# Weighting, summing and turning gathered corner rows: from VectorE to TensorE with diagonal blocks written by ScalarE

**Profiler page.** One profiled execution on the slowest core, in us unless ns is written; L12 is line 12 of the kernel. 1 busy time (PEld: TensorE's weight loads), 2 busy tenths in 40 slices (PEclk: granted clock), 3 DMA queues, 4 the chain that ended last, 5 costly groups with the idle time before them and its releaser, 6 DMA issues. The chain is left out here.

```text
span 7274.6 us, 89393 instructions
## 1 busy us (share of the span) xinstructions
PE 5761.8 (79%) x32962; PEld 2035.3 (28%) x32962; DVE 5787.2 (80%) x12358; ACT 5315.5 (73%) x3820; POOL 1442.7 (20%) x1695
## 2 busy tenths in 40 slices
PE   7888886788769998977777777887777787778787
PEld 3222222344324443422111222222222222222223
DVE  7888887676557765888777788989889898889996
ACT  3332322465545543589999999999999999999996
POOL 3444451000136654610000000000000000000002
PEclk8888887888879998989999999999999999999998
DMA  3111100101000000000000000000000000000000
GB/s 123 50 50 41 53 19 11 30 23 25 12 9 1 1 1 4 1 7 1 1 1 1 1 1 1 1 1 1 12 1 1 1 1 12 1 1 1 1 1 24
DMA packets 45167, 95.26 MB, mean 13 GB/s; under 512 B 7863, under 2 KB 9657, under 8 KB 43578
## 3 DMA queue, kind: packets, MB, share of 16 engines
q1 hardware_dynamic: 43834, 88.44, 3.7%
q0 software_dynamic: 896, 1.06, 0.1%
HBM read 39.14 MB, written 33.55 MB: 10 GB/s over the span
## 5 line engine op out<-in xcount | busy, mean ns | idle before, releaser
L2815 ACT ACTIVATE aa_tanh<-aa_tanh 128x4096 f32<-128x4096 f32 (+5 forms) x1120 | 3671.6, 3368 | 23.6 <-DVE aa_tanh L2995 23.3
L2995 DVE TENSOR_SCALAR aa_tanh<-aa_f_times,aa_g_bias 128x1024 f32<-128x1024 f32 (+18 forms) x5120 | 2986.3, 646 | 475.0 <-PE aa_scores L2861 468.4
L2861 PE MATMUL aa_scores<-aa_tanh,aa_w_spread 128*32 128x512 f32 (+8 forms) x18432 | 2168.4, 584 | 805.7 <-ACT aa_tanh L2815 801.3
L2861 PEld LDWEIGHTS aa_scores<-aa_tanh,aa_w_spread 128*32 128x32 f32 x18432 | 581.0, 112 | 2233.3 <-ACT aa_tanh L2815 1119.8
L2875 PE MATMUL aa_out_sum<-aa_weights,aa_normed 128*128 128x512 f32 (+3 forms) x1152 | 642.8, 642 | 59.6 <-DVE aa_weights L3004 56.9
L2783 POOL TENSOR_SCALAR aa_group_normed<-x_rows,norm_scale,aa_shift_plus 128x128 f32<-128x128 f32 x96 | 92.5, 975 | 2412.4 <-PE aa_turned L2902 1767.3
L860 PE MATMUL near_weights_spread<-near_tap_weights,near_spread_consts 36*64 36x512 f32 x3200 | 429.5, 648 | 66.1 <-DVE near_weighted L507 53.3
L2086 PE MATMUL qa_out<-qa_hidden_rows,qa_weights_in 128*128 128x512 f32 x1024 | 475.3, 607 | 0.0
L880 PE MATMUL near_out_sum<-near_weighted,near_w_out 128*128 128x512 f32 x576 | 359.1, 756 | 103.5 <-DVE near_weighted L507 103.5
L496 DVE TENSOR_TENSOR near_weights_spread<-near_weights_spread,near_values 128x1024 f32<-128x1024 f32 x256 | 314.0, 1227 | 124.1 <-PE near_weights_spread L860 123.6
L427 POOL TENSOR_TENSOR near_tap_weights<-near_hat_y_mask,near_hat_x 128x1024 f32<-128x1024 f32 x144 | 340.0, 2372 | 279.0 <-PE near_weights_spread L860 220.1
(11 more groups left out here) (433 smaller groups left out, 6772.3 us busy)
## 6 DMA issues: line engine op xcount, KB each, us to landing
near_offsets<-near_offset_staged SPq DMA_DIRECT2D x45, 512.0 KB, 3.0
l_taps<-l_scan_in_out SPq DMA_DIRECT2D x256, 64.0 KB, 2.0
x_rows<-in_x SPq DMA_DIRECT2D x4, 2048.0 KB, 15.1
near_offset_y<-near_offsets SPq DMA_DIRECT2D x15, 512.0 KB, 4.0
near_offset_x<-near_offsets SPq DMA_DIRECT2D x15, 512.0 KB, 4.5
near_mask<-near_offsets SPq DMA_DIRECT2D x15, 512.0 KB, 5.4
out_x<-x_rows SPq DMA_DIRECT2D x3, 2048.0 KB, 6.3
out_x<-x_rows SPq DMA_DIRECT2D x8, 256.0 KB, 2.0
```

Source lines behind the costliest of these rows:

```text
L2815: a.activation(TH[:, u % PLACES, 0:length], TH[:, u % PLACES, 0:length], ACT.Tanh).then_inc(th_ready, 1)
L2861: last = t.matmul(sp_[32 * q:32 * q + 32, n % 2, s:e], W2S[:, tt, :], TH[:, p, o + s:o + e], start=tt == 0, stop=tt == 3, tile_position=(0 ...
L2995: ins = v.tensor_scalar(TH[:, p, at[q]:at[q] + w - s], FR[:, m % 2, lo + s:CHUNK], GB[:, key:key + 1], None, ALU.add)
```

**Starting point.**

| what | before |
| --- | --- |
| time, median of three runs | 7276.88 us |
| profiled execution, its own time | 7276.4 us |
| span of the profiled execution | 7274.6 us |
| TensorE (PE) matmuls busy, share of the span | 79% |
| VectorE (DVE) busy | 80% |
| ScalarE (ACT) busy | 73% |
| GpSimd (POOL) busy | 20% |
| VectorE, from 420 to 640 us | 179.29 of 220 us busy |
| TensorE, from 420 to 640 us | 192.42 of 220 us busy |

**Reference program.**

```python
y0 = jnp.floor(sy)
x0 = jnp.floor(sx)
ty = sy - y0
tx = sx - x0
...
for dy, dx, wgt in ((0, 0, (1 - ty) * (1 - tx)), (0, 1, (1 - ty) * tx), (1, 0, ty * (1 - tx)), (1, 1, ty * tx)):
    iy, ix = (y0i + dy, x0i + dx)
    acc = acc + gather(iy, ix) * (wgt * valid(iy, ix))[..., None]
out = (acc * mask[..., None]).sum(axis=3)
out = out.reshape(N, P, C) @ w_out + b_out
```

**Change tried.** The sum of the weights, the four weighted rows' sum and the copy leave VectorE. ScalarE writes four diagonal blocks, each the identity scaled by one corner's weights. TensorE multiplies each corner's rows with its diagonal block and accumulates the four products in PSUM, which weights, sums and turns at once; four matmuls of a block of ones with the same diagonals spread the sum of the weights. Two of the diagonal blocks lie where the sum lay before, two in a free part of the same buffer.

```diff
-        GX, GT, VT = EVB[:, 4 * P:6 * P], EVB[:, 6 * P:8 * P], EVB[:, 8 * P:9 * P]
+        GT, VT = EVB[:, 6 * P:8 * P], EVB[:, 8 * P:9 * P]
+        DG, ONES = [EVB[:, i * P:(i + 1) * P] for i in (4, 5, 10, 11)], sb("ones", [P, P])
...
+            pool.memset(ONES[:, :], 1.0)
...
-                ev(v.tensor_reduce(WS[:, :], W4[:, :, :].rearrange("p y x -> p (y x)"), AX.X, ALU.add))
...
-            def gather_sum(b):
-
-                v.wait_ge(corners_in, (b + 1) * 4 * 16)
-                w = W4[:, :, :].rearrange("p y x -> p (y x)")
-                ev(v.tensor_scalar(GX[:, 0:P], XC[:, 0, :], w[:, 0:1], None, ALU.mult))
-                for c in range(1, 4):
-                    ev(v.scalar_tensor_tensor(GX[:, 0:P], XC[:, c, :], w[:, c:c + 1], GX[:, 0:P], ALU.mult, ALU.add))
-                v.tensor_copy(GX[:, P:2 * P], WS[:, :].to_broadcast([P, P])).then_inc(g_ready, 1)
...
-            CHAIN_FIRST = {9: rank_far, 12: select_far, 15: locate, 18: corners, 21: gather_sum, 24: event_values}
+            CHAIN_FIRST = {9: rank_far, 12: select_far, 15: locate, 18: corners, 24: event_values}
-            CHAIN_WITHIN = {1: locate, 7: corners, 13: gather_sum, 21: event_values}
+            CHAIN_WITHIN = {1: locate, 7: corners, 21: event_values}
...
+            def corner_diagonals(b):
+                a.wait_ge(corners_ready, 1 + b + 1)
+                if b:
+                    a.wait_ge(pp_ready, 1 + USE["c", b - 1, 2] + 1)
+                for c in range(4):
+                    last = a.activation(DG[c], C["ident"], ACT.Copy, scale=W4[:, c // 2, c % 2:c % 2 + 1])
+                last.then_inc(diag_ready, 1)
...
+                    if U % 4 == 0 and t == (19 if U == 0 else 9):
+                        corner_diagonals(U // 4)
...
             def chain_transpose(b):
-                t.wait_ge(g_ready, 1 + b + 1)
+                t.wait_ge(diag_ready, 1 + b + 1)
+                t.wait_ge(cleared, 1 + 4)
                 r = pair(("c", b, 2))
-                for h in range(2):
-                    last = t.matmul(wp[:, r, 0, h * P:(h + 1) * P], GX[:, h * P:(h + 1) * P], C["ident"], start=True, stop=True)
+                for c in range(4):
+                    t.matmul(wp[:, r, 0, P:2 * P], ONES[:, :], DG[c], start=c == 0, stop=c == 3)
+                t.wait_ge(corners_in, (b + 1) * 4 * 16)
+                for c in range(4):
+                    last = t.matmul(wp[:, r, 0, 0:P], XC[:, c, :], DG[c], start=c == 0, stop=c == 3)
                 last.then_inc(pp_ready, 1)
```

More of the change, by code:

```diff
@@ L206, in deform_near @@
         PF, BYX, OE, SXY, FL, GTF, FR = (sb("event_" + n, [P, w]) for n, w in (("pos_row", 2), ("base", 2), ("offset", 3), ("sample", 2), ("floor", 2), ("over", 2), ("fraction", 2)))
-        LIN, WS, ROW64 = sb("event_linear", [P, 1]), sb("event_weight", [P, 1]), sb("event_corner_row", [P, 2])
+        LIN, ROW64 = sb("event_linear", [P, 1]), sb("event_corner_row", [P, 2])
         CC, CW, CD, W4, M4 = (sb("event_" + n, [P, 2, 2]) for n in ("corner", "corner_weight", "corner_distance", "weights", "reach"))
@@ L221, in deform_near @@
                              "projected", "y_ready", "x_done", "flag", "flag_step"))
-        (spilled_first, ox_loaded, oy_loaded, ev_step, ev_done, ranked, sel_ready, rows_ready, posn_ready, corners_ready, g_ready, vt_ready, oh_step, oh_ready, far_max) = (
+        (spilled_first, ox_loaded, oy_loaded, ev_step, ev_done, ranked, sel_ready, rows_ready, posn_ready, corners_ready, diag_ready, vt_ready, oh_step, oh_ready, far_max) = (
             sem(n) for n in ("spilled_first", "offset_x_loaded", "offset_y_loaded", "event_step", "events_found", "events_ranked", "events_selected", "offset_rows_ready", "event_pos_ready",
-                             "corner_rows_ready", "corner_sum_ready", "event_values_ready", "event_at_step", "event_at_ready", "far_max_ready"))
+                             "corner_rows_ready", "corner_diag_ready", "event_values_ready", "event_at_step", "event_at_ready", "far_max_ready"))
         offsets_in, corners_in = sem("event_offsets_in", 0), sem("corners_in", 0)
```

**Estimate beforehand.** In the deformable stage neither engine is full: TensorE and VectorE wait for each other in order. 19 us off, 11.5 us on and perhaps 1.5 us back give 9 us net: 7268 us, between 7257 and 7275 us.

**Effect.** The edit hardly moved the run time (-0.17%).

The changed kernel takes 7263.84 us (median of 20 runs, 7260.49 to 7277.59), the kernel before 7278.07 us (20 runs). The ratio is 0.9983, with a 95% interval from 0.9977 to 0.999: 14.2 us faster, small, but clear of the noise. It was forecast to be 9 us.

What follows compares the result with a forecast made beforehand.

Steps and rivals of the forecast that it cites:

- VectorE's sum is wholly on the path, 19 us: Deformable stage, four images: sum, copy, first product and reduction leave VectorE's own order, taking 19 us off the path.
- Uneven over the images: two long, two short: Deformable stage: the two long images win about 5 us each, the short ones lose about 1 us each.
- Twelve more passes at 3 us an image, 11.5 us in all: TensorE's turning takes 16 passes instead of four; the extra lie on the path before the spread, adding 11.5 us.
- 1.5 us back because TensorE no longer starts slowly behind the two long stalls: TensorE's matmuls after the two long stalls: no more slow start, perhaps 1.5 us back.
- ScalarE's diagonals fall into its idle time: Deformable stage: ScalarE's four diagonal blocks should fall into its idle time; no time of their own in the sum.
- The way to the other side: VectorE waits for the spreads anyway, about 7281 us: Removed 19 us mostly become VectorE waits for spreads, 12 us of passes stay: near 7281 us; slower given 0.06.

**Why the prediction was right or wrong.**

The main cause of the 14.2 us (7278.07 to 7263.84 us) is that a piece of VectorE's work, on the path, is gone (20.0 to 21.7 us by the runs), and that most of its length, about 12 of 19 us, was waiting beside GpSimd; the passes that TensorE got in its place gave back a part. VectorE weighted and summed the gathered corner rows in three accumulating steps and a copy per image, in its own order between the multiplications of the spread weights. In images 2 and 3 GpSimd was multiplying two large tiles at the same moment, and a step that takes 0.35 us alone took up to 2.37, the copy 2.25 instead of 0.23. With the sum merely moved to a place where GpSimd is idle, and nothing removed, the kernel before took 7266.57 us against 7277.07: 10.5 us of the gain without the change.

- *VectorE's sum is wholly on the path, 19 us.* Right. Left out of the kernel before, it gave 21.7 us (95% interval about 15 to 32); put back into the changed kernel, written to a buffer that nobody reads, it cost 20.0 us. That the sum nobody reads took the whole gain away also shows that TensorE's wait for the result was not the cost, but VectorE's time itself.
- *Uneven over the images: two long, two short.* Right: the three steps took 5.10 us in images 2 and 3 each and 1.12 or 1.13 us in images 1 and 4. The first units of images 2 and 3 became 6.9 and 7.1 us shorter; forecast were about 5 each. The prediction read the unevenness off the rows without a reason; the reason, GpSimd, is what moving the sum shows. Its loss of about 1 us in each short image did not come in image 4, which became 3.0 us shorter.
- *Twelve more passes at 3 us an image, 11.5 us in all.* This is the term that was mis-sized. It took the price of four passes, 1.06 us, from image 4 of the kernel before, where TensorE ran at 1.2 GHz (granted clock 0.50) behind its stall; at that price twelve more come to 3.2 us an image and 12.7 in all, not quite the 11.5 of its sum. In image 4 of the changed kernel eight passes took 1.05 or 1.06 us at 2.4 GHz (granted clock 1.00). From the first pass to the next spread, the sixteen against the four of before, it took 1.88 against 0.84 us in image 1, 2.53 against 0.76 in image 2, 2.40 against 0.88 in image 3 and 1.88 against 0.99 in image 4: 5.2 us more in all, not 11.5. By whole times the adding half, ScalarE's diagonals included, costs 6.7 us (changed kernel with the sum back, against before) to 8.4 us (changed kernel against the one with the sum left out). The first of these has a 95% interval of about 1 to 15 us, so the times alone would not rule out 11.5; the traces make the difference.
- *1.5 us back because TensorE no longer starts slowly behind the two long stalls.* Wrong in its place. In images 2 and 3 the four matmuls behind the old stall took 3.78 us before and after; an idle stretch of 3.48 us shortly ahead of them stayed, which is the likely reason but was not tested. The clock came back in image 4, which had been counted as a loss of 1 us: there the four matmuls fell from 3.78 to 1.99 us, the granted clock over the same piece of work rose from 0.73 to 0.86, and the unit became 3.0 us shorter. By the two traces about 1.6 us of this are the sum's own time on VectorE, and as much is the faster clock less the added passes. The runs do not show that removing the sum brings the clock back: with the sum put back those four matmuls took 1.98 us too.
- *ScalarE's diagonals fall into its idle time.* The traces agree: it writes the sixteen blocks in 5.1 us. In image 4 it had waited 10.27 us for VectorE's corner weights just before; in image 2 its idle time ahead of its next activation shrank from 8.68 to 7.32 us.
- *The way to the other side: VectorE waits for the spreads anyway, about 7281 us.* It did not happen; with the sum left out of the kernel before the time fell by 21.7 us, no less than the sum's own 19 us.

With the measured terms, 20.0 to 21.7 us came off and 6.7 to 8.4 us were added. The forecast of 9 us lies within the interval of the result (about 7 to 17 us) and came out low mainly because it priced the passes too high.

The Trainium skill bears on the main cause: "SBUF — State Buffer", section "Who interferes with whom", says that a VectorE instruction with two SBUF inputs, or one in a two-port mode as a copy can be, contends with a GpSimd instruction that reads SBUF, and that the one that issues first holds the shared port pair for its whole length while the other blocks. By that rule the small steps should last about as long as GpSimd's instruction; the traces agree: 2.37 us for a step beside multiplications of 2.35 us. Operations that read PSUM and SBUF kept to 1.22 us beside the same multiplications.

What stays open: what sets the clock in image 4, and the share of image 1. That share can't be read from single traces, since the end of its first unit lay at 166.04 us in one kernel and at 160.97 us in another whose work up to there is the same.

**What to carry to other kernels.**

Before moving a small VectorE operation to another engine, look at the minimum and the maximum of its duration: here 0.35 and 2.37 us for the same shape meant that it stood beside a GpSimd instruction, and a move by two shifts in the order gave 10.5 us, against 14.2 us for the whole change. The changed kernel still holds such a step: VectorE's scan that ranks the far samples takes 0.18 us in image 1 and 2.33 us in each of the others, where GpSimd multiplies beside it. Price added TensorE passes at the clock that they will run at once the stall is gone, not at the one seen behind the stall. Two complementary runs, the removing half alone and the adding half alone, size both terms of such a trade when the difference is only 0.2%, though here to several microseconds only; the trace of each sizes a small term better.

**What was not expected of the hardware.**

A large VectorE operation with both inputs in SBUF met GpSimd in both orders. Started 0.7 us ahead of GpSimd it took its usual 1.22 us, and GpSimd's multiplication 2.71 instead of 2.36 us; started 0.9 us behind it, in the run with the sum moved, it took 2.57 us and GpSimd 2.37. In these two cases the one that started first kept its usual time and the other paid.

A short idle time just ahead of matmuls does not tell by itself how fast they run. In image 4 of the kernel before four of them took 3.78 us behind an idle time of 2.90 us, and 1.99 us in the changed kernel behind 1.27 us; but in image 2 of the changed kernel they took 3.78 us behind only 0.82 us, with another idle time of 3.48 us one group earlier. In both slow cases the granted clock in the stretch was below 1.00 (0.73 and 0.83).
